# Rows scattered to expert regions per sequence, one tile list for all sequences, finished rows scattered to the output

**Profile.** The page is one execution under the profiler, slowest core; times in us unless marked ns, Lnnn a source line. Parts: engine busy times, 40 slices in busy tenths (PEclk is TensorE's granted clock), DMA queues, the critical chain, the costliest instruction groups (busy, mean ns, idle before and its releaser), DMA issues.

```text
span 138.1 us, 2276 instructions
## 1 busy us (share of the span) xinstructions
PE 83.2 (60%) x530; PEld 67.8 (49%) x530; DVE 93.4 (68%) x369; ACT 79.5 (58%) x209; POOL 89.2 (65%) x100
## 2 busy tenths in 40 slices
PE   0899996197696991959999999999800000000000
PEld 0345656125254891959999999999700000000000
DVE  1269998995999968882667846543269578664562
ACT  4159672973547547575766866776685650550540
POOL 3034359632788798888777777777778777877700
PEclk9999996555868655589999999999995555555555
DMA  4999993063112120728544354554442445244334
GB/s 120 284 314 349 337 297 107 0 204 104 38 38 59 38 57 19 177 48 229 126 113 113 107 147 97 135 99 141 110 136 57 129 120 133 75 112 116 109 81 114
DMA packets 20653, 17.93 MB, mean 130 GB/s; under 512 B 2192, under 2 KB 17568, under 8 KB 20640
## 3 DMA queue, kind: packets, MB, share of 16 engines
q1 hardware_dynamic: 18336, 13.06, 31.7%
q0 software_dynamic: 2304, 4.72, 14.5%
HBM read 10.56 MB, written 7.21 MB: 129 GB/s over the span
## 4 chain that ended last, share of the span: by engine, by line
POOL 37%; DVE 26%; issue 14%; PE 14%; DMA 4%; ACT 1%; POOLq 1%; SPq 0%; DVEq 0%
POOL og L680 21%; POOL xg L666 17%; DVE h L759 6%; DVE zcand L752 3%; PE bank L334 3%; PE bank L403 3%; DVE st L769 3%; DVE cand L746 2%; DVE sT L766 2%; DMA og<-expert_out_rows,slot 2%; DMA xT<-xT_dram 2%; PE bank L324 2%; PE bank L312 1%; PE bank L313 1%; PE bank L421 1%
## 5 line engine op out<-in xcount | busy, mean ns | idle before, releaser
L666 POOL DMA_INDIRECT xg<-x_rows,gidx x40 | 41.6, 1039 | 16.5 <-issue 11.6
L680 POOL DMA_INDIRECT og<-expert_out_rows,slot x32 | 30.3, 946 | 9.8 <-issue 9.8
L564 ACT ACTIVATE hgT<-bank,b 128x128 f32<-128x128 f32 x80 | 22.7, 367 | 11.4 <-PE bank L403 10.8
L421 PE MATMUL bank<-w,hgT 128*128 x160 | 22.2, 284 | 2.2 <-ACT hgT L564 2.2
L403 PE MATMUL bank<-xgT,w1x 128*128 128x128 f32 x160 | 23.2, 292 | 0.0
L421 PEld LDWEIGHTS bank<-w,hgT 128*128 128x128 f32 x160 | 20.3, 199 | 2.6 <-issue 2.6
L403 PEld LDWEIGHTS bank<-xgT,w1x 128*128 128x128 f32 x160 | 21.2, 206 | 0.4 <-ACT xgT L537 0.4
L933 DVE TENSOR_TENSOR osb<-bank,b 128x128 f32<-128x128 f32 x40 | 9.7, 285 | 13.3 <-PE bank L421 13.3
L957 DVE SCALAR_TENSOR_TENSOR og<-og,score,x 128x128 f32<-128x128 f32 x32 | 10.9, 343 | 10.4 <-DMA og<-expert_out_rows,slot 9.3
L530 ACT ACTIVATE og<-og,nmr,rstd 128x128 f32<-128x128 f32 x28 | 11.6, 481 | 7.0 <-DVE nmr L972 7.0
L312 PE MATMUL bank<-xT,gate_w 128*128 128x512 f32 x16 | 12.2, 856 | 4.1 <-DMA xT<-xT_dram 4.1
(11 more groups left out here) (99 smaller groups left out, 134.0 us busy)
## 6 DMA issues: line engine op xcount, KB each, us to landing
expert_out_rows<-osb SPq DMA_DIRECT2D x20, 128.0 KB
xT<-xT_dram SPq DMA_DIRECT2D x8, 256.0 KB, 5.8
x_rows<-x SPq DMA_DIRECT2D x8, 256.0 KB, 2.6
out_dram<-og SPq DMA_DIRECT2D x6, 256.0 KB, 2.3
w<-w_dram SPq DMA_DIRECT2D x1, 1024.0 KB, 10.6
xg<-x_rows,gidx POOLq DMA_INDIRECT x40, 3.1
ch<-ch_dram SPq DMA_DIRECT2D x1, 604.0 KB, 6.7
b<-b_dram SPq DMA_DIRECT2D x1, 512.0 KB, 4.8
```

Of the source, the lines that this page charges most:

```text
L421: last = nc.tensor.matmul(o, hgT[:, q % 2, j, k, :], w2f[:, bass.ds(e[j] * H + k * C, C)], start=(k == 0), stop=(k == H // P - 1))
L564: last = nc.scalar.activation(hgT[:, q % 2, j, k, :], hT_ps[q % 2][:, (j * (H // P) + k) * P:(j * (H // P) + k + 1) * P], ACT.Gelu, bias=b ...
L666: nc.gpsimd.indirect_dma_start(out=xg[:, first_tile(q) + j, :], out_offset=None, in_=x1_dram[g], in_offset=bass.IndirectOffsetOnAxis(ap=gi ...
L680: nc.gpsimd.indirect_dma_start(out=og[:, i, :], out_offset=None, in_=o_dram[g], in_offset=bass.IndirectOffsetOnAxis(ap=slot[:, g, t:t + 1] ...
```

**Starting point.**

| what | value |
|---|---|
| time, median of 3 runs | 140.32 us (139.2 to 141.49) |
| span of the profiled execution | 138.1 us |
| busy: DVE, POOL, PE, ACT | 93.4, 89.2, 83.2, 79.5 us |
| chain that ended last, by engine | POOL 37%, DVE 26%, issue 14%, PE 14%, DMA 4% |
| indirect gathers of rows, L666 | 40, 41.6 us busy |
| indirect gathers of expert outputs, L680 | 32, 30.3 us busy |
| first transpose of an expert tile, L377, in the chain | 46.88 us |
| VectorE, 128x512: scan L759, candidate L746, gated L752, sum L766 | mean 1211, 739, 730, 691 ns |
| granted TensorE clock, 0 to 20, 20 to 40, 40 to 60, 60 to 103 us | 1.00, 0.64, 0.60, 1.00 of full speed |

**Reference program.**

```python
z    = sigmoid(x @ Wz.T + bz)                  # in the log domain in the reference
h[t] = (1 - z[t]) * h[t-1] + z[t] * g(x @ Wh.T + bh)[t]      # h[-1] = 0.5, g(v) = max(v + 0.5, sigmoid(v)) 
x    = layernorm(x + h)                        # (4096 tokens, 128)
logits = (x @ w_red) @ normalized(wg).T        # (4096, 8)
idx, score = argmax(softmax(logits)), max(softmax(logits))
hid  = gelu(x @ W1[idx] + b1[idx])             # 128 -> 256
o    = (hid @ W2[idx] + b2[idx]) * score       # 256 -> 128
out  = layernorm(x + o)
```

**Change tried.** The layernorm's row and the gate logits of a token travel together. One matmul per 128 tokens gives the (negated, centred) row and the logits, ScalarE copies them and sums the squares, and each sequence's rows are scattered by GpSimd, as soon as its slots are known, to a buffer in HBM with a region of 33 tiles per expert; the rank runs on over the sequences. After the eighth sequence VectorE makes one list of the used tiles, from which SyncE loads four tiles' rows and W1 weights at a time by register addresses (36 tiles always, 3 more if the counts ask for them). First norm and score are computed in slot order; W2 and b2 are centred beforehand, so that the second norm needs squares alone, and the inverse root is two Newton steps on VectorE. Finished rows go from slot order to the output by an indirect scatter, padding rows dropped by the bound. The two groups, the token table, the copies of W1 on VectorE, the expert rows in HBM and the final gather are gone.

```diff
+            def to_rows(s):                                   # TensorE
+                pe.wait_ge(s_done, s + 1)
...
+                for j in range(TB):
+                    last = nc.tensor.matmul(row_tile(j), sT[:, s % RING, j * P:(j + 1) * P], to_row[:, :], start=True, stop=True)
+                last.then_inc(row_done, 1)
...
             def x_transpose(q):
-                if q < 2:
-                    pe.wait_ge(z_done, B - 1 + q)
-                pe.wait_ge(xg_done[q % 4], landed(q))
+                pe.wait_ge(xn_done, q // 2 + 1)
...
+            def down_tile(o, hid, e):
+                for k in range(K):
+                    nc.tensor.matmul(o, hid[:, k, :], w2f[:, bass.ds(e * H + k * C, C)], start=(k == 0), stop=False)
+                return nc.tensor.matmul(o, cb[0:3, CB_ONES:CB_ONES + P], b2p[:, bass.ds(e * C, C)], start=False, stop=True)
...
+            gates(1)
+            for s in range(B):
+                to_rows(s)
+                if s + 2 < B:
+                    gates(s + 2)
+                rank(s)
...
+            pe.wait_ge(list_done, 1)
             x_transpose(0)
             x_transpose(1)
             up(0)
...
+            for q in range(Q):
+                if q % 2 == 0:
+                    e_of = numbers(ENG.PE, texp[0:1, 2 * q:2 * q + 4], E - 1)
                 if q + 2 < Q:
                     x_transpose(q + 2)
                 if q + 1 < Q:
                     up(q + 1)
+                down(q, e_of[2 * (q % 2):2 * (q % 2) + 2])
...
+            def keep_rows(s):                                 # ScalarE
+                act.wait_ge(row_done, s + 1)
+                nc.scalar.copy(pay[:, tiles(s), 0:C + E].rearrange("p (a b) c -> p a b c", a=2), row_all).then_inc(copied, 1)
...
+                for j in range(TB):
+                    last = nc.scalar.activation(junk[:, j, :], pay[:, s * TB + j, 0:C], ACT.Square,
+                                                accum_out=pay[:, s * TB + j, SSQ:SSQ + 1])
+                last.then_inc(squared, 1)
...
+            def load_tiles(a):                                # SyncE
+                rows = numbers(ENG.SP, trow[0:1, a:a + 4], PAD_TILE)
+                e = numbers(ENG.SP, texp[0:1, a:a + 4], E - 1)
+                for i in range(4):
+                    load_rows(rows[i], a + i)
+                for i in range(4):
+                    load_w1(e[i], a + i)
...
+            sp.wait_ge(scat_done, 16 * NT)
+            sp.wait_ge(padded, 16 * (E + 1))
+            for a in range(0, MAIN, 4):
+                load_tiles(a)
...
+            def scatter_rows(s):                              # GpSimd
+                pool.wait_ge(slot_done, s + 1)
...
+                for t in range(s * TB, (s + 1) * TB):
+                    nc.gpsimd.indirect_dma_start(out=slots_dram, out_offset=bass.IndirectOffsetOnAxis(ap=slot[:, t:t + 1], axis=0),
+                                                 in_=pay[:, t, :], in_offset=None).then_inc(scat_done, 16)
+            def store_tile(i, stored):
+                nc.gpsimd.indirect_dma_start(out=out_d, out_offset=bass.IndirectOffsetOnAxis(ap=xg_id[:, i, :], axis=0),
+                                             in_=qy[:, i, :], in_offset=None, bounds_check=N - 1, oob_is_err=False).then_inc(stored, 16)
...
+            def rsqrt(out, v, tmp, chain, c):                 # VectorE
+                nc.vector.tensor_scalar(out.bitcast(i32), v.bitcast(i32), -0.5, RSQRT_MAGIC, ALU.mult, ALU.add).then_inc(chain, 1)
+                for n, (a, b) in enumerate(RSQRT_STEPS):
+                    dve.wait_ge(chain, c + 3 * n + 1)
+                    nc.vector.tensor_tensor(tmp[:, 0], out, out, ALU.mult).then_inc(chain, 1)
+                    dve.wait_ge(chain, c + 3 * n + 2)
+                    nc.vector.scalar_tensor_tensor(out=tmp[:, 1], in0=tmp[:, 0], scalar=a, in1=v, op0=ALU.mult, op1=ALU.mult).then_inc(chain, 1)
+                    dve.wait_ge(chain, c + 3 * n + 3)
+                    nc.vector.scalar_tensor_tensor(out=out, in0=tmp[:, 1], scalar=b, in1=out, op0=ALU.add, op1=ALU.mult).then_inc(chain, 1)
...
+            def normalize(t):
+                if t >= RING:
+                    dve.wait_ge(xT_done, 2 * (t - RING) + 2)
+                dve.wait_ge(ln1, LN1 * batch_of(4 * t) + RSQRT + 1)
+                nc.vector.tensor_tensor(xn[:, t % RING, :, :], xg[:, 4 * t:4 * t + 4, 0:C], over(rstd1[:, 4 * t:4 * t + 4], C),
+                                        ALU.mult).then_inc(xn_done, 1)
+            def residual(q):
+                dve.wait_ge(down_done, q + 1)
+                dve.wait_ge(amp_done, batch_of(2 * q) + 1)
                 for j in range(2):
+                    i = 2 * q + j
+                    last = nc.vector.scalar_tensor_tensor(out=qy[:, i, :], in0=o_ps[q % 2][:, j * C:(j + 1) * C],
+                                                          scalar=amp[:, i:i + 1], in1=xg[:, i, 0:C], op0=ALU.mult, op1=ALU.add)
+                last.then_inc(q_done, 1)
+            def second_norm(a, b, chain, c, done):
+                nc.vector.scalar_tensor_tensor(out=v2[:, a:b], in0=ssq2[:, a:b], scalar=1.0 / C, in1=veps[:, a:b],
+                                               op0=ALU.mult, op1=ALU.add).then_inc(chain, 1)
+                dve.wait_ge(chain, c + 1)
+                rsqrt(rstd2[:, a:b], v2[:, a:b], nr[:, :, a:b], chain, c + 1)
+                dve.wait_ge(chain, c + RSQRT + 1)
+                nc.vector.tensor_tensor(qy[:, a:b, :], qy[:, a:b, :], over(rstd2[:, a:b], C), ALU.mult).then_inc(done, 1)
+            def finish(t):
+                dve.wait_ge(sq_done, 2 * t + 2)
+                second_norm(4 * t, 4 * t + 4, ln2, LN2 * t, y_done)
...
             for s in range(B):
+                choose(s)
+                if s + 1 < B:
+                    scan(s + 1)
+                if s * W2_PART < E * K:
+                    sum_w2(s)
+                place(s)
+                if s + 1 < B:
+                    add_input(s + 1)
+                if s + 2 < B:
+                    candidate(s + 2)
+                    gated(s + 2)
+            tile_list()
+            norm_batch(0)
+            normalize(0)
+            norm_batch(1)
+            score_batch(0)
+            for t in range(QUADS):
+                for n in range(2, len(LN1_BATCHES)):
+                    if 4 * (t + 1) == LN1_BATCHES[n][0]:
+                        norm_batch(n)
+                if t + 1 < QUADS:
+                    normalize(t + 1)
+                for n in range(1, len(LN1_BATCHES)):
+                    if 4 * t == LN1_BATCHES[n][0]:
+                        score_batch(n)
+                residual(2 * t)
+                residual(2 * t + 1)
+                if t:
+                    finish(t - 1)
+            finish(QUADS - 1)
+            rest()
```

More of the change, by code:

```diff
@@ L10 @@
 N = B * S
+NT = N // P
 TB = S // P
[L12 to L25, removed]
+K = H // P
 LN_EPS = 1e-5
 NORM_MIN = 1e-4
+TG = TB + 1
+REGION = NT + 1
+PAD_TILE = E * REGION
+SLOT_ROWS = (PAD_TILE + 1) * P
+SG = (N + E * (P - 1)) // P
+MAIN = NT + E // 2
+REST = SG - MAIN
+Q = MAIN // 2
+QUADS = MAIN // 4
+assert MAIN % 4 == 0
+GAP, SSQ, ID = C, C + E, C + E + 1
+W = C + E + 2
+NO_ROW = 1 << 20
+RSQRT_MAGIC = 1597332800.0
+RSQRT_STEPS = ((-0.5128788876527846, 1.50886211559015), (-0.5070852367278095, 1.507052526087))
 CF_IDENT = 0
@@ L129, in build_mingru_top1_moe @@
-        gidx = sb("gidx", [P, G, SG], u32)
+        to_row = sb("to_row", [P, C + E])
+        w2 = sb("w2", [P, E * K, C])
+        w2_minus = sb("w2_minus", [P, E * K])
+        b1 = sb("b1", [P, E * K])
+        b2 = sb("b2", [E, C])
+        b2_sum = sb("b2_sum", [E, 1])
+        b2_left = sb("b2_left", [E, 2, C])
+        b2_part = sb("b2_part", [E, 3, C], bf16)
+        b2p = sb("b2p", [3, E * C], bf16)
+        mx = sb("mx", [P, TB])
+        key = sb("key", [P, TB, E])
+        kmx = sb("kmx", [P, TB])
@@ L161, in build_mingru_top1_moe @@
-        ld_gate, ld_rt, ld_cf, ld_cb, ld_ch, ld_w1, ld_w2, ld_b1, ld_b2 = (sem(n) for n in (
+        texp_f = sb("texp_f", [P, SG])
+        trow_f = sb("trow_f", [P, SG])
+        texp = sb("texp", [P, SG + 1], i32)
+        trow = sb("trow", [P, SG], i32)
+        prow = sb("prow", [P, E], i32)
+        xg = sb("xg", [P, SG, W])
+        xg_id = xg[:, :, ID:ID + 1].bitcast(u32)
+        v1 = sb("v1", [P, SG])
+        rstd1 = sb("rstd1", [P, SG])
+        dev1 = sb("dev1", [P, SG])
+        veps = sb("veps", [P, SG])
@@ new lines, in build_mingru_top1_moe @@
+        nr = sb("nr", [P, 2, SG])
+        zgap = sb("zgap", [P, SG, E])
+        tan = sb("tan", [P, SG, E])
+        den = sb("den", [P, SG, E])
+        esum = sb("esum", [P, SG])
+        esc = sb("esc", [P, SG])
+        amp = sb("amp", [P, SG])
+        xn = sb("xn", [P, RING, 4, C])
+        w1x = sb("w1x", [P, W1_RING, H])
+        xgT = sb("xgT", [P, RING, 2 * P])
+        hgT = sb("hgT", [P, RING, 2, K, P])
+        qy = sb("qy", [P, SG, C])
```

(217 more changed lines are left out.)

876 lines of the change are left out of this document (265 added, 611 removed).

**Forecast.** Late routing, then a loop serialized between TensorE and VectorE, bound the kernel: first transpose at 76 us, loop about 75 us from 77 to 152, then norms, scatters and landing, near 163 us. Predicted 161 us, 147 to 174; slower by over 2% 0.86.

**Effect.** Slower: a run takes 43.4% more time than it did.

The changed kernel takes 201.21 us (median of 4 runs, 200.42 to 206.77; 200.92 without the longest), the kernel before 140.44 us beside it: a ratio of 1.434, 95% interval 1.423 to 1.445. Times over 1.5% above the fastest of their kernel (206.77 here, 172.85 and 166.87 in the experiments) come from a slower state into which any kernel can fall, and ratios and differences leave them out. The direction was forecast; the time lies 27 us above the range.

The account below looks back on a forecast made before the run.

Parts of the forecast that it names:

- its two causes: Where the gain is given back twice: no expert tile starts before all eight sequences are routed, and the loop serializes.
- No expert tile starts before all eight sequences are routed: list at 65, first transpose at 76.: Routing before the expert loop: list at 65 us, last scattered row at 70, first transpose at 76, against 46.88 before.
- The 6.3 us per sequence: VectorE's routing: scan, candidate, gated, sum, about eight small operations and the wait for rows, about 6.3 us per sequence.
- TensorE waits each time for two residuals, nine small operations and two 512-wide multiplies: 3.8 us.: Top of each loop round: TensorE's transpose waits 3.8 us for VectorE's normalize, behind a residual and an older second norm.
- Its own work per four tiles 5.3 us; some 9 us a round.: Expert loop: TensorE's work per four tiles, with bias products and hand-overs, 5.3 us; with the wait some 9 us a round.
- About 75 us from 77 to 152.: Whole expert loop: rounds of some 9 us and two with 2 us of first norm, about 75 us.
- Behind it: norms 4, four scatters 5, landing 2.8.: After the loop's end at 152 us: norms 4, four scatters 5, landing 2.8 us, giving a time near 163 us.
- The other side: Rival: 5 us sequences, norm hidden, GpSimd's 5 us per four tiles; list 55, end 121, total 135 us; faster 0.08.

**Why the prediction had the direction and its two causes, and missed the size.**

The kernel is slower for two reasons, and the runs size both. First and largest: in each round of four tiles TensorE's first step is a transpose that needs VectorE's next normalize, which VectorE's order puts behind the residual of the pair that TensorE has just finished and behind the second norm of four older tiles. With nothing changed but that order the kernel took 172.2 us instead of 200.9, so it costs 28.7 of the 61 us, the waits and the slower TensorE clock that they bring together. Second: no expert tile starts before the list of all eight sequences, at 77.07 us instead of 46.88; with three of the eight sequences left out of the routing the kernel with the better order took 153.3 us, 18.9 less.

**"No expert tile starts before all eight sequences are routed: list at 65, first transpose at 76."** Right: 63.1 and 77.07 us. The 6.3 us per sequence that the prediction added up from VectorE's operations were 6.0. That a later list delays the end by as much was assumed there and is shown by the run with five sequences (second round 18.8 us earlier, end 18.9 us earlier, one run).

**"TensorE waits each time for two residuals, nine small operations and two 512-wide multiplies: 3.8 us."** Right, with eight small operations in place of nine: four of the rounds waited 3.48 or 3.49 us. It is seen in the chain of waits of the changed kernel (start us, us, what), between the last product of one round and the transpose of the next:

```profile
116.83 0.61 DVE qy L787 x2
...
119.53 0.70 DVE xn L779
120.27 0.69 PE spare_ps L344 x2
```

The engine's own wait before that transpose was 3.48 us; in the two rounds that also hold a first norm it was 5.31 and 5.45, and in the one that has no older four to finish yet 1.30.

**"Its own work per four tiles 5.3 us; some 9 us a round."** This is the step that failed: the sum adds a wait to each round and prices the work behind it as if TensorE had not waited. 5.3 us is what the work takes at the full clock: 5.33 in the kernel whose rounds don't wait, and 5.39 busy in the one round of the changed kernel with a granted clock of 0.92. But that figure came from rows of a stretch of the kernel before in which TensorE never waited. In the changed kernel seven of the eight rounds after the first begin behind a wait of 3.48 us or more, and behind it the granted clock falls from its upper level, 2.4 GHz, to its lower, 1.2 GHz: it was 0.50 of full speed from 107.6 to 115.5 us, behind a wait of 5.31. The work of a round then takes up to 9.6 us, at a granted clock of 0.61. Rounds lasted 8.4 to 15.0 us. With products into an unused bank run during the waits the clock stayed at 1.00 and the time was 186.6 us, so the clock alone is 14.4 us or more of the miss. One of these restarts, and the same eight products further on in the round:

```profile
135.31 0.69 PE L344 MATMUL spare_ps<-cf,xn 128*128 128x128 f32 x2 [5.45 <-DVE xn L779]
135.79 1.91 PE L355 MATMUL h_ps<-xgT,w1x 128*128 128x128 f32 x8
...
140.34 1.06 PE L355 MATMUL h_ps<-xgT,w1x 128*128 128x128 f32 x8
```

The trace of the kernel before had a sign of it: its clock was 0.64 and 0.60 from 20 to 60 us, where TensorE waits between short pieces of work (2.81 us for the routing at 55.11 us), and 1.00 in the busy stretch behind.

The Trainium skill, TensorE: Matmul & The Clock Gate, section "HAM oscillation — how this bites in real kernels", describes this pattern for a matmul loop whose every step begins with a wait for a transfer: it restarts at the lower clock each time. The trace agrees, here with waits for VectorE: eight products took 1.91 us behind the wait of 5.45 us and 1.06 us further on. Behind the shortest wait, 1.30 us, they took 1.06 us at once.

**"About 75 us from 77 to 152."** It was 101 us. A small part is the adding up: nine rounds of 5.3 us with eight waits of 3.8 us are 78 us, and 80 or more with the first norms, not 75. Beside the clock it lacked the wait between the first transpose and the second round, 77.07 to 88.52 us. The second batch of the first norm asks for the rows of tiles 4 to 11, and SyncE issues rows and weights of four tiles in 4.9 us, one transfer every 0.52 us. VectorE waited for rows twice: 11.4 us for the first four tiles, and 7.70 us for this batch. In the kernel with the better order, a second batch of four tiles moved the second round forward by 5.7 us, but the time only from 172.2 to 170.1 us, which one run cannot tell from no gain; with the last batch, of 16 tiles, split as well it was 162.7.

**"Behind it: norms 4, four scatters 5, landing 2.8."** It was 20.8 us, not 12. The norms of the last three rounds end at 176.9, 181.2 and 183.4 us, and their twelve scatters queue on GpSimd, 1.29 us apart from 177.71 on: the last is issued at 192.28, and the program ends 6.8 us after that. The prediction counted the last four alone. In the kernel with the better order too GpSimd sets the end: the last 20 scatters run without a gap from 136.86 us on, and TensorE's last product ends at 148.47.

**The other side, "sequences of 5 us and a loop that hides the norm: 135 us".** The loop can hide the norm, and its rounds are then 5.33 us, as short as that rival wanted. Even so the kernel takes 172.2 us, and 162.7 with smaller batches. In the trace of the kernel with the better order the stage starts 31.6 us later than in the kernel before (78.47 against 46.88), lasts 16.6 us longer, and what follows it is 16.7 us shorter: what stays is as much as the later start. The kernel before began its experts after half the sequences, beside the routing of the rest. No run here gives the changed kernel that overlap back, so this is read from the traces and not tested.

What isn't settled: how much of the 30 us later start belongs to the one list and how much to the way from list to first transpose (14 us: the last scatters, eight padding stores, register reads and loads in SyncE's queue). Only the first was varied, and through the number of sequences.

**What to carry to other kernels.**

When a loop is passed from one engine to another and back, look in the program order of the second for what the first needs next, and put that ahead of the work that depends on the step just finished: here the same instructions in another order are worth 29 us of 201. A duration read from a stretch in which TensorE never waits is not its duration in a loop where it waits each round; take it from rows behind a wait. And before giving up an overlap (experts beside routing) for a cheaper transfer, count what the later start passes on to the end: here all of it, as far as one run shows.

**What the runs showed of the hardware.**

Reading the sum of a Square from ScalarE's accumulator is an instruction of its own: in the changed kernel the 36 squares in the loop took 303 ns each and the 36 readings behind them 189 ns. A scatter of 128 rows on GpSimd comes at nearly the same pace as a gather did: 1.29 us from one to the next, against 1.25 in the kernel before. A transfer of SyncE with addresses from registers takes 0.33 us of its queue, and the next begins 0.52 us after it.

```profile
L479 ACT ACTIVATE junk<-qy 128x128 f32<-128x128 f32 x36 | 10.8, 303 | 2.6 <-DVE qy L787 2.6
...
L479 ACT ACTIVATION_READ_ACCUMULATOR junk<-qy 128x1 f32 x36 | 6.8, 189 | 0.0
```

These are groups of ScalarE in the changed kernel (count, busy us, mean ns, idle before).
